# Squares in the direct matrix's buffer, and Pool's first diagonal spread ahead of time, in the second stage of a state-space and mixture-of-experts layer

## The chip, the cores and the metric

The kernel runs on one core of one Trainium2 chip. The metric is the device time of one execution in microseconds (us), and the time told is the median of several runs. The engines are TensorE (PE, with its weight loads as PEld), VectorE (DVE), ScalarE (ACT), GpSimd (Pool), and SyncE (SP), which here does nothing but issue DMAs. Each engine works through its own instructions in order and waits at semaphores for the others.

## What is computed

The layer normalizes x (8 batches of 1024 tokens, 256 channels) and adds to it a recurrent branch and an expert branch.

```python
x = L0_attn_x
xn = _layernorm(x, axis=-1)
x = x + _L0_attn_ref(xn, ...) + _L0_ffn_ref(xn, ...)

# in the recurrent branch, per channel d (512 of them), state of 16:
u = conv4(rmsnorm(xn) @ Win + b_in) + conv_b
def step(hc, u_t):
    hc = jnp.einsum('bdr,drs->bds', hc, A) + u_t[:, :, None] * Bv[None]
    y = jnp.einsum('bds,ds->bd', hc, Cv)
    return (hc, y)
_, ys = jax.lax.scan(step, h0, u)
return ys @ Wout + b_out + xn

# in the expert branch: softmax scores of 16 experts, the best 2 per token
routed = jnp.einsum('bse,bseo->bso', g_topk, xe)     # xe = xn @ Wr[e].T + br[e]
shared = (jnp.einsum('bsd,eod->bso', xn, Ws) + jnp.sum(bs, axis=0)) / N_s
return xn + routed + shared
```

## The kernel before

The program has three stages, one behind the other. The first (`phase1`) normalizes, projects and routes the tokens. The second (`powers_and_experts`, from about 248 to 690 us in the profile) does two unrelated things side by side. The third (`recurrence`) runs the scan with the matrices of the second and sums up.

In the second stage, the **expert work** goes over 144 tiles of 128 routed token rows. For a tile, SP loads the rows (`XE<-rows`), TensorE turns them (`psXE`), ScalarE copies them (`XTE`), TensorE multiplies them by the expert's weights (`psYE`), Pool has gathered the expert's bias into one of six buffers `YE` by an indirect DMA (`bias`, line 885), VectorE adds product and bias (line 1027), and SP stores the sum (`results<-YE`). Pool gathers biases four tiles ahead. The gather for a tile goes into the buffer of the tile six before it, so it waits until that tile's store has landed: during tile u, Pool waits for the landed store of tile u-2.

The **power work** builds powers of the 16x16 state matrices, kept as block-diagonal 128x128 matrices: `Dm` is the direct matrix, `DT` its transposed partner. There are 64 groups of 8 channels. One pass of `body(h)`, of which there are 8, takes two blocks of 4 groups, z=0 and z=1 (the change calls a pass a half batch). One pass has 22 pieces, in this order on every engine (`PIECES`): `first` for z=0 and z=1, six levels each for z=0 and z=1 in turn, then `finish` and the first square of z=0, the same of z=1, and the second and third squares of both in turn. With 18 of the 22 pieces comes one expert tile. The four pieces without one are the first `first`, both `finish`, and the last square. The third square of z=0 has tile 17, the second `first` tile 0 of the next pass.

A level n is 16 matmuls into `psA` from `XR` and `Dm` (line 1074) and 16 into `psB` from `YR` and `DT` (line 1078). ScalarE and VectorE copy the results back, VectorE spreads the next `Dm` and Pool the next `DT` (both line 875: a compact 16-column block is multiplied by the mask `own` to a 128x512 block-diagonal tile). For level 0, `Dm` is spread from the input by VectorE in `start`, and `DT` by Pool in `first`, so that level 0 waits for both. After level 5 of each z, SP stores `Dm` and `YR` (`store_powers`). A square multiplies into `psA` (line 1089); VectorE spreads the result into `DT`, used as scratch here, and turns it into `Dsq` (line 1018), which SP stores and which is the factor of the next square. `start(h+1, 0)` stands behind the third square of z=0 in VectorE's order, and `start(h+1, 1)` behind the last square.

Since the squares use `DT`, Pool's `first` waits for the last turned square of its z (`s_sqd`). It stands in Pool's order behind the bias gather of tile 17.

SP's order in a pass is, per tile, a load of rows for five tiles ahead (it reads a row number from SBUF first) and the store of this tile. Added to these are two loads of input matrices behind level 0, two stores of powers behind level 5, three stores of responses behind the first square, and one store behind each square, for each z.

## Time and profile before

| | us |
|---|---|
| median of 3 runs | 1078.62 (1074.88 to 1081.65) |
| the profiled execution | 1083.44, its span 1081.5 |
| PE busy | 942.8 (87%), mean granted clock 0.944 |
| Pool busy | 662.5 (61%) |
| DVE busy | 604.3 (56%) |
| ACT busy | 477.8 (44%) |

The span is the stretch of the profiled execution from its first to its last instruction, and the 1.9 us between it and the execution's own time lie around it. Shares of busy time are means over three unlike stages. The 7 boundaries between passes of the second stage, near 305, 359, 413, 467, 521, 575 and 630 us, are read in the timelines below.

### The profile page before, as it was taken

The page shows a single profiled execution, that of the slowest core. Times are in us where ns is not written, and L with a number is a line of the kernel's source. Part 1 is how long each engine was busy: PE and PEld are TensorE (multiplying, and loading weights), DVE is VectorE, ACT ScalarE, POOL GpSimd, SP SyncE. Part 2 cuts the span into 40 slices and gives each one's busy share as a digit, 9 for nine tenths or more (in the row PEclk, how much of TensorE's full clock was granted, in tenths as well). Part 3 has the DMA queues.
Part 4 walks back from the last instruction along what each step waited for, and adds up shares of the span by engine and source line. Part 5 has one row for each costly group of instructions (what it writes and reads, how often), then busy time and mean ns, then how long its engine had stood idle before and what let it go on. Part 6 is the DMA issues. An engine that isn't in the chain of part 4 may idle for free. (4 is left out here: it accounts for less than half of the span.)

```text
span 1081.5 us, 27503 instructions
## 1 busy us (share of the span) xinstructions
PE 942.8 (87%) x7693; PEld 692.2 (64%) x7694; DVE 604.3 (56%) x1867; ACT 477.8 (44%) x1423; POOL 662.5 (61%) x623
## 2 busy tenths in 40 slices
PE   5999999906989798979897989499999998899887
PEld 2555445504767676767676767487777775777775
DVE  5798777636755555555555556134445445455554
ACT  4998889901323132313131313123333334666664
POOL 2387877766655655555555554346656664777775
PEclk9999999966999898989898989669999999999999
DMA  6355554395766666666666666956666652777776
GB/s 223 113 176 173 167 162 161 132 340 110 195 196 178 188 175 193 175 189 172 192 177 183 175 189 189 169 147 137 145 165 153 143 132 68 200 204 208 202 210 179
DMA packets 181345, 188.93 MB, mean 175 GB/s; under 512 B 70100, under 2 KB 151140, under 8 KB 180964
## 3 DMA queue, kind: packets, MB, share of 16 engines
q1 hardware_dynamic: 159028, 128.94, 41.1%
q0 software_dynamic: 19200, 52.45, 19.8%
q10 hardware_dynamic: 3056, 6.82, 1.8%
q8 instruction: 27, 0.44, 0.2%
q14 instruction: 34, 0.28, 0.1%
HBM read 109.49 MB, written 78.65 MB: 174 GB/s over the span
## 5 line engine op out<-in xcount | busy, mean ns | idle before, releaser
L885 POOL DMA_INDIRECT YE<-in_br,EB x144 | 144.6, 1004 | 135.8 <-DMA results<-YE 113.4
L1053 PE MATMUL psYE<-W,XTE 128*128 x576 | 165.8, 412 | 8.6 <-issue 2.7
L271 POOL DMA_INDIRECT rows<-XN,posu x128 | 127.5, 996 | 43.9 <-issue 39.1
L1598 POOL DMA_INDIRECT G<-results,pos x128 | 123.2, 963 | 39.5 <-issue 38.7
L1627 PE MATMUL psO<-TM,YT 128*128 128x256 f32 x512 | 123.9, 385 | 15.9 <-DVE O L1690 15.3
L1053 PEld LDWEIGHTS psYE<-W,XTE 128*128 128x128 f32 x576 | 102.3, 198 | 39.4 <-issue 29.0
L311 ACT ACTIVATE U<-psU,scale 64x256 f32<-64x256 f32 x256 | 120.1, 469 | 13.5 <-PE psU L375 10.4
L920 ACT ACTIVATE XR<-psA 128x64 f32<-128x64 f32 x96 | 21.5, 224 | 229.0 <-PE psB L1078 229.0
L375 PE MATMUL psU<-W,XT 128*128 128x512 f32 x256 | 121.3, 596 | 0.0
L1627 PEld LDWEIGHTS psO<-TM,YT 128*128 128x128 f32 x512 | 92.1, 190 | 33.5 <-issue 22.7
L875 POOL TENSOR_TENSOR DT<-XR,own 128x512 f32<-128x512 f32 x80 | 84.4, 1055 | 46.4 <-ACT XR L922 46.0
L1074 PE MATMUL psA<-XR,Dm 128*64 128x64 f32 (+1 forms) x1536 | 72.5, 242 | 35.2 <-POOL DT L875 30.3
L1074 PEld LDWEIGHTS psA<-XR,Dm 128*64 128x64 f32 x1536 | 58.3, 148 | 69.7 <-issue 69.7
L1282 POOL COPY US<-U 128x512 f32 (+1 forms) x64 | 67.1, 1064 | 54.5 <-PE psM L1448 39.7
L1690 DVE SCALAR_TENSOR_TENSOR O<-G,PG,O 128x256 f32<-128x256 f32 x128 | 62.2, 486 | 66.3 <-DMA G<-results,pos 56.0
L1027 DVE TENSOR_TENSOR YE<-psYE,YE 128x256 f32<-128x256 f32 x144 | 60.1, 418 | 65.5 <-PE psYE L1053 65.2
L1652 ACT ACTIVATE YT<-psY,BT 128x128 f32<-128x128 f32 x248 | 70.9, 369 | 56.1 <-PE psY L1616 52.2
L942 ACT ACTIVATE XTE<-psXE 128x256 f32<-128x256 f32 x144 | 55.5, 385 | 87.0 <-PE psXE L1041 86.2
L1448 PE MATMUL psM<-TM,US 64*128 64x80 f32 x1024 | 77.9, 298 | 13.5 <-DMA TM<-responses 13.5
L1404 DVE TENSOR_TENSOR HX<-psSc,HX 128x480 f32<-128x480 f32 (+1 forms) x64 | 36.0, 562 | 96.0 <-PE psSc L1468 96.0
L1291 POOL TENSOR_TENSOR YB<-Yc,own 128x2048 f32<-128x2048 f32 x16 | 57.9, 3621 | 50.0 <-PE psC L1480 50.0
L1041 PE MATMUL psXE<-ident,XE 128*128 128x128 f32 x288 | 63.3, 303 | 27.9 <-DMA XE<-rows 27.9
(184 smaller groups left out, 1723.7 us busy)
## 6 DMA issues: line engine op xcount, KB each, us to landing
XE<-rows SPq DMA_DIRECT2D x144, 128.0 KB
results<-YE SPq DMA_DIRECT2D x144, 128.0 KB
DL<-stash_d SPq DMA_DIRECT2D x16, 1024.0 KB, 5.7
stash_d<-Dsq SPq DMA_DIRECT2D x48, 256.0 KB, 2.7
W<-in_x SPq DMA_DIRECT2D x16, 512.0 KB, 5.5
partial<-W SPq DMA_DIRECT2D x16, 512.0 KB, 3.5
TM<-responses SPq DMA_DIRECT2D x31, 256.0 KB, 6.7
R<-partial SPq DMA_DIRECT2D x62, 128.0 KB
```

Of the source, the lines that this page charges most:

```text
L271: nc.gpsimd.indirect_dma_start(out=rows[:, :], out_offset=bass.IndirectOffsetOnAxis(ap=posu[:, g % RN, r, k:k + 1], axis=0), in_=XN[:, g % ...
L311: last = nc.scalar.activation(U[e * T:(e + 1) * T, 2 * i + h, :], psU[q][h * T:(h + 1) * T, e * D:(e + 1) * D], ACT.Copy, scale=scale[h * ...
L375: last = nc.tensor.matmul(psU[i % 2][:], XT[:, i % 2, k, :], WIN[:, k, :], start=(k == 0), stop=(k == KD - 1))
L875: return eng.tensor_tensor(out.rearrange("p j (c s) -> p j c s", c=CG), compact.unsqueeze(2).to_broadcast([P, GB, CG, NST]), own[:].unsque ...
L885: nc.gpsimd.indirect_dma_start(out=YE[:, i % RY, :], out_offset=None, in_=t["br"], in_offset=bass.IndirectOffsetOnAxis(ap=EB[:, i:i + 1], ...
L1053: last = nc.tensor.matmul(psY[q][:], XTE[:, q, k, :], W[:, k, bass.ds(col, D)], start=(k == 0), stop=(k == KD - 1))
L1074: nc.tensor.matmul(psA[z][c, j, 0:2 * (lo + m) + NST], Dm[z][:, j, c], XR[z][:, j, T - m - lo:T + NST + m + lo], start=True, stop=True)
L1282: nc.gpsimd.tensor_copy(US[:, j, :, :].rearrange("p i (c b) -> p i c b", b=BATCH), src.rearrange("p (b c) i -> p i c b", b=BATCH)).then_in ...
L1448: last = nc.tensor.matmul(psM[j % 2][:, e, i * MW:(i + 1) * MW], US[half, j, i, :], TM[half, q, j, i, :], start=True, stop=True, skip_grou ...
L1598: nc.gpsimd.indirect_dma_start(out=G[:, r, k, :], out_offset=None, in_=results[:, :], in_offset=bass.IndirectOffsetOnAxis(ap=pos[:, k, i:i ...
L1627: last = nc.tensor.matmul(psO[q][:, 0:D], YT[:, q, j, :], WO[:, j, :], start=(j == 0), stop=(j == KI - 1))
L1652: last = nc.scalar.activation(YT[:, q, j, :], psY[q][:, j, :], ACT.Identity, bias=BT[:, 1, j, at(T + 1 - i)])
```

## The change

The squares now spread into `Dm` and turn from there, so that `DT` is no longer touched between level 5 and the next level 0. Pool's `first(k, z)` for the next pass moves to the first square of z in this pass (only `first` of pass 0 stays where it was) and no longer waits for turned squares. VectorE gets two new waits: the first square's spread into `Dm[z]` waits until the stores of the powers, which read `Dm[z]`, have landed (`s_stp`), and `start` waits until the squares turned from `Dm[z]` are done (`s_sqd`). Number, sizes and engines of all other instructions are as they were.

```diff
@@ -890,13 +890,17 @@
                 bias(i)
 
             def body(h):
+                def first(k, z):
+                    if k > 0:
+                        pool.wait_ge(s_lev[z], LEVELS * k)
+                    pool.wait_ge(s_A[z], 32 * (k + 1))
+                    spread(nc.gpsimd, DT[z][:], A1T[:, z, :, :]).then_inc(s_initd[z], 1)
+
                 def power(what, z, n=0):
-                    if what == "first":
-                        if not isinstance(h, int) or h > 0:
-                            pool.wait_ge(s_lev[z], LEVELS * h)
-                            pool.wait_ge(s_sqd[z], 2 * SQUARES * h)
-                        pool.wait_ge(s_A[z], 32 * (h + 1))
-                        spread(nc.gpsimd, DT[z][:], A1T[:, z, :, :]).then_inc(s_initd[z], 1)
+                    if what == "first" and h == 0:
+                        first(0, z)
+                    if what == "sq" and n == 0 and h + 1 < NH:
+                        first(h + 1, z)
                     if what == "level" and n < LEVELS - 1:
                         pool.wait_ge(s_xc[z], LEVELS * h + n + 1)
                         spread(nc.gpsimd, DT[z][:], XR[z][:, :, T:T + NST]).then_inc(s_dt[z], 1)
@@ -958,6 +962,7 @@
                     dve.wait_ge(s_stp[z], 32 * h)
                     dve.wait_ge(s_fin[z], 2 * h)
                     dve.wait_ge(s_sq[z], SQUARES * h)
+                    dve.wait_ge(s_sqd[z], 2 * SQUARES * h)
                 dve.wait_ge(s_A[z], 32 * (h + 1))
                 nc.vector.tensor_copy(XR[z][:, :, T - 1], BZ[:, 0, g])
                 nc.vector.tensor_copy(XR[z][:, :, T + NST], BZ[:, 1, g])
@@ -1011,12 +1016,14 @@
                             dve.wait_ge(s_sts[z][0], 32 * h + 16)
                         elif not isinstance(h, int) or h > 0:
                             dve.wait_ge(s_sts[z][n], (32 - 16 * n) * h)
-                        spread(nc.vector, DT[z][:], psA[z][:, :, spare(0):spare(0) + NST]).then_inc(s_sqd[z], 1)
+                        if n == 0:
+                            dve.wait_ge(s_stp[z], 32 * (h + 1))
+                        spread(nc.vector, Dm[z][:], psA[z][:, :, spare(0):spare(0) + NST]).then_inc(s_sqd[z], 1)
                         if n < SQUARES - 1:
                             nc.vector.tensor_copy(XR[z][:, :, T:T + NST], psA[z][:, :, spare(0):spare(0) + NST]).then_inc(s_sqx[z], 1)
                         dve.wait_ge(s_sqd[z], 2 * (SQUARES * h + n) + 1)
                         nc.vector.transpose(Dsq[z][:, n % 2, :, :].rearrange("p j c -> p (j c)"),
-                                            DT[z][:].rearrange("p j c -> p (j c)")).then_inc(s_sqd[z], 1)
+                                            Dm[z][:].rearrange("p j c -> p (j c)")).then_inc(s_sqd[z], 1)
                     if what == "sq" and z == 0 and n == SQUARES - 1 and not (isinstance(h, int) and h == NH - 1):
                         start(h + 1, 0)
```

Pool's order from the last level of one pass to the second level of the next, before (`YE<-in_br,EB` is a bias gather; the number in `pe_stored` is that of the buffer whose store it waits for; 0 and 1 at names are z):

```order
L885 DMA YE<-in_br,EB 128x256 [waits pe_stored4]
L885 DMA YE<-in_br,EB 128x256 [waits pe_stored5]
L885 DMA YE<-in_br,EB 128x256 [waits pe_stored0]
L885 DMA YE<-in_br,EB 128x256 [waits pe_stored1]
L885 DMA YE<-in_br,EB 128x256 [waits pe_stored2]
L885 DMA YE<-in_br,EB 128x256 [waits pe_stored3]
L875 TENSOR_TENSOR DT0<-A1T,own 128x512 [waits pe_matrices0,pw_square_spread_then_turned0,pw_level0]
L875 TENSOR_TENSOR DT1<-A1T,own 128x512 [waits pe_matrices1,pw_square_spread_then_turned1,pw_level1]
L885 DMA YE<-in_br,EB 128x256 [waits pe_stored4]
L875 TENSOR_TENSOR DT0<-XR0,own 128x512 [waits pw_level_x_copied0]
```

And the same stretch of Pool's order in the changed kernel:

```order
L885 DMA YE<-in_br,EB 128x256 [waits pe_stored4]
L875 TENSOR_TENSOR DT0<-A1T,own 128x512 [waits pe_matrices0,pw_level0]
L885 DMA YE<-in_br,EB 128x256 [waits pe_stored5]
L875 TENSOR_TENSOR DT1<-A1T,own 128x512 [waits pe_matrices1,pw_level1]
L885 DMA YE<-in_br,EB 128x256 [waits pe_stored0]
L885 DMA YE<-in_br,EB 128x256 [waits pe_stored1]
L885 DMA YE<-in_br,EB 128x256 [waits pe_stored2]
L885 DMA YE<-in_br,EB 128x256 [waits pe_stored3]
L885 DMA YE<-in_br,EB 128x256 [waits pe_stored4]
L875 TENSOR_TENSOR DT0<-XR0,own 128x512 [waits pw_level_x_copied0]
```

The two spreads from `A1T` moved ahead by five and four bias gathers. The gathers of tiles 13 to 17 and of the next tile 0 now follow one another with only the second spread between, and the first spread of a level (from `XR0`) stands directly behind the gather of the next pass's tile 0, as it did.

VectorE's first squares in a middle pass, before (`psYE` lines are the expert tiles' additions):

```order
L1007 TENSOR_REDUCE QC<-XR0 128x4
L875 TENSOR_TENSOR DT0<-psA0,own 128x512 [waits pw_squares_stored0_0,pw_squared0]
L1016 COPY XR0<-psA0 128x4x16
...
L1018 STREAM_TRANSPOSE Dsq0<-DT0 128x512 [waits pw_square_spread_then_turned0]
...
L875 TENSOR_TENSOR DT1<-psA1,own 128x512 [waits pw_squares_stored1_0,pw_squared1]
```

And in the changed kernel:

```order
L1012 TENSOR_REDUCE QC<-XR0 128x4
L875 TENSOR_TENSOR Dm0<-psA0,own 128x512 [waits pw_powers_stored0,pw_squares_stored0_0,pw_squared0]
L1023 COPY XR0<-psA0 128x4x16
...
L1025 STREAM_TRANSPOSE Dsq0<-Dm0 128x512 [waits pw_square_spread_then_turned0]
...
L875 TENSOR_TENSOR Dm1<-psA1,own 128x512 [waits pw_powers_stored1,pw_squares_stored1_0,pw_squared1]
```

Nothing moved on VectorE; each first square has one more semaphore to wait for.

## Rows read from the trace of the kernel before

**Rows 1.** Page, part 5: the levels' first products on TensorE.

```profile
L1074 PE MATMUL psA<-XR,Dm 128*64 128x64 f32 (+1 forms) x1536 | 72.5, 242 | 35.2 <-POOL DT L875 30.3
```

**Rows 2.** Windows: us, busy of PE, PEld, DVE, ACT, POOL; clock, DMA share, GB/s.

```profile
456.00:466.00 10.00, 8.59 (x60) 7.72 (x59) 9.05 (x25) 1.59 (x5) 1.90 (x2) 1.00 0.62 191
466.00:476.00 10.00, 6.22 (x73) 5.14 (x73) 3.26 (x16) 0.99 (x7) 6.59 (x6) 0.66 0.72 223
```

**Rows 3.** Timeline of TensorE, first, fourth and seventh boundary: start, us, what, idle before.

```profile
307.54 0.78 PE L1074 MATMUL psA<-XR,Dm 128*64 128x64 f32 x16 [4.37 <-POOL DT L875]
...
463.56 1.03 PE L1053 MATMUL psYE<-W,XTE 128*128 x4
469.78 1.12 PE L1074 MATMUL psA<-XR,Dm 128*64 128x64 f32 x16 [5.19 <-POOL DT L875]
...
472.17 1.91 PE L1053 MATMUL psYE<-W,XTE 128*128 x4
474.01 1.12 PE L1074 MATMUL psA<-XR,Dm 128*64 128x64 f32 x16
...
476.96 0.69 PE L1074 MATMUL psA<-XR,Dm 128*64 128x64 f32 x16
...
479.64 0.69 PE L1074 MATMUL psA<-XR,Dm 128*64 128x64 f32 x16
...
632.98 1.12 PE L1074 MATMUL psA<-XR,Dm 128*64 128x64 f32 x16 [4.94 <-issue]
```

**Rows 4.** Timeline of Pool around the fourth boundary.

```profile
451.57 0.95 POOL L885 DMA_INDIRECT YE<-in_br,EB  x1 [3.71 <-DMA results<-YE]
...
461.78 0.95 POOL L885 DMA_INDIRECT YE<-in_br,EB  x1 [1.85 <-DMA results<-YE]
466.85 1.52 POOL L885 DMA_INDIRECT YE<-in_br,EB  x1 [4.12 <-DMA results<-YE]
468.39 2.06 POOL L875 TENSOR_TENSOR DT<-A1T,own 128x512 f32<-128x512 f32 x2
470.61 0.98 POOL L885 DMA_INDIRECT YE<-in_br,EB  x1 [0.16 <-issue]
```

**Rows 5.** Timeline of VectorE, squares and the start of the next pass.

```profile
451.95 0.69 DVE L875 TENSOR_TENSOR DT<-psA,own 128x512 f32<-128x512 f32 x1 [1.34 <-PE psA L1089]
...
455.44 0.69 DVE L875 TENSOR_TENSOR DT<-psA,own 128x512 f32<-128x512 f32 x1 [1.36 <-PE psA L1089]
...
457.84 0.69 DVE L875 TENSOR_TENSOR DT<-psA,own 128x512 f32<-128x512 f32 x1 [0.51 <-PE psA L1089]
...
463.05 0.13 DVE L962 COPY XR<-BZ 128x4 f32 x1
...
463.64 0.68 DVE L875 TENSOR_TENSOR Dm<-A,own 128x512 f32<-128x512 f32 x1
...
466.86 0.68 DVE L875 TENSOR_TENSOR Dm<-A,own 128x512 f32<-128x512 f32 x1
```

**Rows 6.** Timeline of SP, its DMA issues around the fourth boundary.

```profile
447.70 0.35 SPq L816 DMA_DIRECT2D results<-YE  x1
...
448.95 0.62 SPq L823 DMA_DIRECT2D stash_y<-YR  x1
...
452.50 0.57 SPq L823 DMA_DIRECT2D stash_y<-YR  x1
...
459.36 0.34 SPq L816 DMA_DIRECT2D results<-YE  x1
...
463.75 0.33 SPq L816 DMA_DIRECT2D results<-YE  x1
...
466.29 0.33 SPq L816 DMA_DIRECT2D results<-YE  x1
...
472.55 0.34 SPq L816 DMA_DIRECT2D results<-YE  x1
...
477.94 0.36 SPq L816 DMA_DIRECT2D results<-YE  x1
```

## The prediction

> **What bounds the kernel now.** The change touches the second stage alone, so I read first the page's costliest groups for an idle time that a moved Pool spread could end. The group of the levels' first products has one: 35.2 us of idle TensorE, 30.3 of them ended by Pool's spread of `DT` [rows 1]. The windows of 10 us across one boundary between passes show the same loss from above: TensorE is busy 8.59 us in the window before the boundary, and 6.22 us in the one that holds it, at a granted clock of 0.66 in place of 1.00 [rows 2]. Then the timelines of the single engines around that boundary, the fourth, say what ends last.
>
> On TensorE the last product of the pass ends at 463.56 + 1.03 = 464.59, and level 0 of the next pass begins at 469.78, after 5.19 us idle. The first of the seven boundaries has 4.37 and the last 4.94; all seven together have the 35.2 us [rows 1, 3]. From level to level TensorE takes 479.64 - 476.96 = 2.68 us once it is at speed. The first two steps behind the gap take 4.23 and 2.95, so 1.8 us more: the product in between takes 1.91 against 1.03 for the one ahead of the gap, at the lower of the two clock levels [rows 2, 3]. A boundary thus costs 5.2 + 1.8 = 7.0 us. Behind the first gap TensorE was at the higher level (0.78 against 1.12 for the same products), so that one is its idle time only.
>
> On Pool, both first spreads run at 468.39, 2.06 us for the two, so 1.03 each; the first is done at 469.42, and TensorE starts 0.36 later. Why so late: the gather of tile 17 stands ahead of them in Pool's order and only began at 466.85, after 4.12 us idle, when the store of tile 15 had landed [rows 4]. SP issued that store at 463.75 [rows 6]. The last turned square of z=0, the wait that the change removes, was long done: VectorE's next copies start at 463.05, and its own first spread of `Dm` ends at 464.32 [rows 5]. So the boundary is bound by Pool's place in the order, behind a gather that follows SP's late stores, and less by the semaphore.
>
> **What is removed.** With both spreads at the first squares, level 0 of z=0 needs only VectorE's `Dm`, 464.32, and TensorE's own order, 464.59. The gap of 5.19 goes to about nothing. Level 0 of z=1 needs the second `Dm`, ready at 466.86 + 0.68 = 467.54, against 464.59 + 2.68 = 467.27 by TensorE's order; it starts near 467.65. By TensorE alone the z=0 level 1 would follow at 470.3, against 476.96 now.
>
> **What is late next.** Pool's first spread from `XR0` gates that level 1, and in its order it stands directly behind the gather of the next tile 0. This gather waits for the landed store of tile 16, and SP issues that store at 466.29, being several us behind the additions [rows 6]; nothing in the change makes SP quicker. From issue to the gather's start the trace gives 463.75 to 466.85, 3.10 us; 447.70 to 451.57, 3.87; and 459.36 to 461.78, 2.42 [rows 4, 6]. I take 3.5, toward the upper rows, since the window of the boundary has the higher DMA share, 0.72 against 0.62 [rows 2]. Then come the gather, 0.98, the spread, 1.03, and the 0.36 to TensorE, with 0.02 between: 2.4 us [rows 3, 4]. Level 1 of z=0 starts at 466.29 + 3.5 + 2.4 = 472.2, which is 1.9 later than TensorE could and 4.8 earlier than now.
>
> The same again one level on: level 2 of z=0 stands behind the gather that waits for tile 0's store, issued at 472.55: 472.55 + 3.5 + 2.4 = 478.45, against 472.2 + 5.36 = 477.6 by TensorE. Another 0.9 us is given back. For level 3 the store of tile 2 counts, issued at 477.94 at the latest: 483.8, which is what TensorE needs anyway, 478.45 + 5.36 = 483.8. Before, level 3 came at 476.96 + 2 x 5.36 = 487.7. So **3.9 us** per boundary stay of the 7.0. Seven boundaries: 27.3 us. They differ (the first has no slow stretch to give back, the others up to 1 us more idle), and I leave these offsets against each other.
>
> With the landing at 2.42, the three levels come at 471.1, 477.4 and 482.8, and 4.9 us stay, 34 in all. With 3.87 it is 3.5 and 25. The Trainium skill ("DMA: Bandwidth & Descriptors", section "Anatomy of one DMA — SWDGE (gpsimd) path") fits a DMA of GpSimd's queue by 2.0 us plus its bytes at 436 GB/s; for a 128 KB store that would be 2.3 us, if it held for SP's queue too. The rows above are all longer, so the trace decides against taking it; by that rule level 3 would come at 482.7 and the seven boundaries would give 35 us.
>
> **What is added.** The moved spreads cost Pool the same 1.03 each. The first runs at the first square of z=0, where Pool sat idle for 3.71 us until 451.57 [rows 4]; the second runs behind the following gather, 452.52 to 453.6, some 11 us before its reader. The gathers behind them follow stores, not Pool: the next ones waited 1.85 and 4.12 us. So both cost nothing; without that cover they would cost 1.03 each.
>
> `start` now waits for the turned square just ahead of it. In the trace its copies begin at 463.05 without that. I have no row for the wait; between nothing and 0.2 us, against a cover of 464.59 - 464.32 = 0.27 us in front of level 0 [rows 3, 5]. I take nothing.
>
> The first square's spread now waits until the powers have landed. The later of the two stores is issued at 448.95 for z=0 and at 452.50 for z=1 [rows 6]; the spreads begin at 451.95 and 455.44, with 1.36 and 0.51 us of idle VectorE behind them [rows 5]. By the landings above, 2.42 to 3.87, z=0 would wait 0 to 0.9 us, all of it absorbed by the 1.36, and z=1 would wait 0 to 0.9, of which at most 0.4 passes on to the following squares, the next tiles' additions (queued behind the spread on VectorE) and `start`. These stores move more than a tile's store, so I go near the upper end: 0.3 us in each of the 8 passes, **2.4 us**. This cannot be a gain.
>
> **The sum**: 27.3 - 2.4 = 25 us. The profiled execution would go from 1083.44 to 1058.4. It lies 4.8 above the median of the three runs, 1078.62; carried over to the median, the forecast is 1053.6.
>
> **The rivals.**
>
> First, TensorE alone bounds the boundary: 35.2 idle and six times 1.8 come back, 46, less 2.4: 1035. It takes tile 16's store landed 470.3 - 2.4 - 466.29 = 1.6 us after issue, below every row. Chance 0.08.
>
> Second, the gates on Pool stay nearly as late as the old one. With TensorE running on, row loads, stores of squares and responses come closer together, and if landings stretch to 5.5 us or more, 1.9 us or less per boundary stay: 13 - 2.4 = 11 us, 1068, and 1075 at 6.5 us. For it speaks that the boundary window already has a DMA share of 0.72; against it, that the longest row has 3.87. A measurement of this kernel tells about 1% from no change, some 11 us, so this one reads as no change. Chance 0.11.
>
> Third, slower: the new wait for the stored powers takes the place of the old one. If SP is still behind when level 5 ends, the power stores go out late, VectorE stands at the first square with the additions of tiles 13 and 14 queued behind it, and TensorE's products of the tiles after wait for these. It strikes all 8 passes. Each us beyond 455.44 + 0.51 counts fully: to lose 1% net of the gain, 38 us, it takes 4.8 us a pass, so powers that land 452.50 + 8.2 or later. At 9 us it would be 5.6 a pass, 44 us: 1096. For it: SP is behind by several us at the boundary, and a shorter boundary gives it less time to catch up. Against it: ahead of the squares a tile's store at 447.70 was followed at once by the power stores, so SP was level again then, twelve levels after the boundary. Chance 0.04.
>
> Fourth, the change does not do what it says: Pool's moved spreads come too late for level 0 after all. That would take Pool to be 11 us behind at the squares. It would be 1079. Chance 0.02.
>
> **How the numbers follow.** The forecast has 0.75. Faster by over 1%: the forecast and the first rival, with a little left of the second: 0.84. Within 1%: 0.12. Slower by over 1%: 0.04. The range reaches from a gain of 42 us, close to the first rival, to one of 12: landings of 3.87 and stored powers that cost 1.5 a pass, 25 - 12. That is 1037 to 1067.
>
> **What the new profile would show.** Level 0 behind the boundary starts within 0.5 us of the last product, and Pool's two spreads from `A1T` lie 11 us or more ahead of it. TensorE's granted clock at the boundary stays at or near 1.00. A wait of 1 to 2 us stands at level 1 of z=0 and a shorter one at level 2, both ended by Pool, whose gathers ahead of them were released by `results<-YE`. VectorE's first square of z=1 waits some tenths for the stored powers. Wrong would be the forecast if the wait at level 1 is above 4 us, if it is nil, or if SP's power stores go out more than 1 us after the last level's tile is stored.

## The result: 10 us faster, not 25

| | kernel before | changed kernel |
|---|---|---|
| median of 20 runs | 1081.99 us | 1071.3 us (1066.38 to 1077.91) |
| ratio | | 0.9906, 95% interval 0.9889 to 0.9923 |
| profiled execution, its span | 1083.44, 1081.5 | 1070.42, 1068.6 |

The ratio means 10.2 us (0.94% of 1082). The forecast was 25 us and a time of 1053.6 in a range from 1037 to 1067, so the measured time lies outside the range. Of the 4.3 us by which it does, 3.4 come from the kernel before, whose median of 20 runs is that much above the 1078.62 that the forecast started from; the gain too is below the range's smallest, 10.2 against 12. It is close to what the second rival, the gates that stay late, was to give (11 us).

The profile after first shows where the second stage now waits. In the list of waits over that stage (engine, tile, line, releaser: us in total, times, longest), TensorE's waits for Pool's spreads are down from 30.3 us in 6 waits [rows 1] to 13.2 us in 16, and a wait is there that the kernel before did not have: VectorE for the stored powers, 32.1 us in 15 waits.

```profile
POOL YE L885 <- DMA results<-YE: 138.5, 81, 5.0
...
DVE Dm L875 <- DMA stash_y<-YR: 32.1, 15, 3.6
...
PE psA L1081 <- POOL DT L875: 13.2, 16, 2.0
```

The windows of 10 us around the fifth boundary, with the same columns as before, show no window like that of [rows 2] with a clock of 0.66. The clock still falls in three of the seven, though, behind smaller waits: in the first and seventh behind level 0 of z=0, in the third behind level 2. The last row is from the first:

```profile
503.00:513.00 10.00, 9.06 (x66) 7.89 (x66) 8.94 (x26) 1.54 (x4) 1.91 (x2) 1.00 0.54 163
513.00:523.00 10.00, 7.67 (x114) 5.48 (x111) 5.94 (x22) 2.23 (x12) 5.02 (x5) 1.00 0.78 240
...
308.00:310.00 2.00, 2.00 (x16) 1.26 (x16) 2.00 (x10) 0.00 (x0) 1.56 (x3) 0.50 0.73 178
```

TensorE's timeline at the fifth boundary answers to [rows 3]. The row at 493.72 is level 5 of z=1, the last of its pass; the levels at 512.81, 516.02, 519.23 and 527.34 are level 0 of z=0 and z=1 and levels 1 and 2 of z=0; 532.78 is level 3.

```profile
493.72 0.77 PE L1081 MATMUL psA<-XR,Dm 128*64 128x80 f32 x16
...
511.75 1.13 PE L1060 MATMUL psYE<-W,XTE 128*128 x4 [0.94 <-ACT XTE L946]
512.81 0.69 PE L1081 MATMUL psA<-XR,Dm 128*64 128x64 f32 x16
...
516.02 0.69 PE L1081 MATMUL psA<-XR,Dm 128*64 128x64 f32 x16
...
519.23 0.69 PE L1081 MATMUL psA<-XR,Dm 128*64 128x64 f32 x16 [0.48 <-POOL DT L875]
...
523.06 0.69 PE L1081 MATMUL psA<-XR,Dm 128*64 128x64 f32 x16 [0.61 <-POOL DT L875]
...
527.34 0.69 PE L1081 MATMUL psA<-XR,Dm 128*64 128x64 f32 x16 [1.47 <-POOL DT L875]
...
532.78 0.69 PE L1081 MATMUL psA<-XR,Dm 128*64 128x64 f32 x16
```

Ahead of the slow stretch of the first boundary stands a wait of a kind that the kernel before had at none, for the rows of a tile; the seventh has one of 1.44 us:

```profile
306.52 0.44 PE L1048 MATMUL psXE<-ident,XE 128*128 128x128 f32 x2 [1.29 <-DMA XE<-rows]
```

The gap is gone: level 0 follows the product ahead of it directly. Before, the fourth level 0 came after 5.19 us idle. It is not quite at TensorE's own time, though: the product ahead of it waited 0.94 us for ScalarE's copy of the tile's turned rows, and on the mean of the seven boundaries level 0 stands 18.3 us behind level 5 of z=1, where TensorE's own steps take 17.7 (464.59 - 446.94). At 519.23 a wait of 0.48 for Pool begins a row of three, 0.48, 0.61 and 1.47. The idle times are smaller than what is lost, since TensorE does the tile's turn and product in between: levels 1, 1 (z=1) and 2 stand 3.2, 3.8 and 4.3 us apart in place of 2.68 [rows 3].

Pool answers to [rows 4]:

```profile
496.80 1.06 POOL L875 TENSOR_TENSOR DT<-A1T,own 128x512 f32<-128x512 f32 x1
...
499.03 1.06 POOL L875 TENSOR_TENSOR DT<-A1T,own 128x512 f32<-128x512 f32 x1
...
517.14 0.95 POOL L885 DMA_INDIRECT YE<-in_br,EB  x1 [0.92 <-DMA results<-YE]
518.12 1.06 POOL L875 TENSOR_TENSOR DT<-XR,own 128x512 f32<-128x512 f32 x1
520.84 0.99 POOL L885 DMA_INDIRECT YE<-in_br,EB  x1 [1.66 <-DMA results<-YE]
...
525.21 0.98 POOL L885 DMA_INDIRECT YE<-in_br,EB  x1 [2.30 <-DMA results<-YE]
526.22 1.06 POOL L875 TENSOR_TENSOR DT<-XR,own 128x512 f32<-128x512 f32 x1
```

Both spreads from `A1T` run at 496.80 and 499.03, more than 12 us ahead of level 0. The gather at 517.14 waits for tile 16's store, and the spread for level 1 follows it at 518.12. The gather at 525.21 waits for tile 0's store, and the spread for level 2 follows it at 526.22.

SP answers to [rows 6]; the first row is tile 11's store, 502.95 tile 13's, 514.60 tile 16's and 520.91 tile 0's of the next pass:

```profile
494.49 0.36 SPq L816 DMA_DIRECT2D results<-YE  x1
...
495.74 0.61 SPq L823 DMA_DIRECT2D stash_y<-YR  x1
...
499.05 0.57 SPq L823 DMA_DIRECT2D stash_y<-YR  x1
500.64 0.36 SPq L811 DMA_DIRECT2D XE<-rows  x1
502.95 0.34 SPq L816 DMA_DIRECT2D results<-YE  x1
...
514.60 0.33 SPq L816 DMA_DIRECT2D results<-YE  x1
...
517.04 0.33 SPq L816 DMA_DIRECT2D results<-YE  x1
...
520.91 0.34 SPq L816 DMA_DIRECT2D results<-YE  x1
```

And VectorE answers to [rows 5]; 500.96 and 503.71 are the first squares of z=0 and z=1, 502.33 is the addition of tile 13, 510.43 the first copy of `start`:

```profile
500.96 0.69 DVE L875 TENSOR_TENSOR Dm<-psA,own 128x512 f32<-128x512 f32 x1 [3.53 <-DMA stash_y<-YR]
...
502.33 0.38 DVE L1034 TENSOR_TENSOR YE<-psYE,YE 128x256 f32<-128x256 f32 x1
...
503.71 0.69 DVE L875 TENSOR_TENSOR Dm<-psA,own 128x512 f32<-128x512 f32 x1 [0.68 <-DMA stash_y<-YR]
...
510.43 0.17 DVE L967 COPY XR<-BZ 128x4 f32 x1 [0.31 <-DVE Dsq L1025]
```

The later of the two power stores of z=0 goes out at 495.74 and VectorE's spread begins at 500.96, 5.2 us later. The addition of tile 13 stands behind it in VectorE's order and ends at 502.71. SP had issued its row load at 500.64 and stands until the sum is there, 502.95; without a wait a tile's store follows its load by 0.7 us or less.

Now a measure over all seven boundaries, from level 5 of z=1 to level 3 of z=0 in the next pass, read from the same timelines (493.72 to 532.78 is 39.06 here): 40.50 us on the mean before (39.36 to 41.21), 38.23 after (36.97 to 39.79). By TensorE's own steps it would be about 33.8: 17.7 over the squares to level 0, and 6 x 2.68 for the levels. The stretch from there to the next level 5 grew by 0.2 us. So 2.1 us a boundary are saved, 14.6 in all in the two profiled executions, whose spans differ by 12.9. Spans of single executions are not to be read more finely than this: the third stage, which no edit touches, differs by up to 5.3 us among the profiled executions of this document. The sums over boundaries are therefore given beside them.

### The profile page after: what moved, and what is told of

The parts are those of the page before. It is cut to its first block and busy times, and to the rows that moved or that the text cites. A ratio compares the mean times of both kernels' runs of the same rounds, so it can differ in the third digit from the quotient of the medians.

```text
span 1068.6 us, 27517 instructions
## 1 busy us (share of the span) xinstructions
PE 936.9 (88%) x7693; PEld 683.7 (64%) x7694; DVE 599.8 (56%) x1867; ACT 477.8 (45%) x1423; POOL 664.7 (62%) x623
## 5 line engine op out<-in xcount | busy, mean ns | idle before, releaser
L1060 PE MATMUL psYE<-W,XTE 128*128 x576 | 163.0, 406 | 16.3 <-ACT XTE L946 6.4
L1060 PEld LDWEIGHTS psYE<-W,XTE 128*128 128x128 f32 x576 | 99.4, 192 | 49.2 <-issue 39.3
L311 ACT ACTIVATE U<-psU,scale 64x256 f32<-64x256 f32 x256 | 120.1, 469 | 15.2 <-PE psU L375 12.1
L1455 PE MATMUL psM<-TM,US 64*128 64x80 f32 x1024 | 77.9, 298 | 14.8 <-DMA TM<-responses 14.8
L1081 PEld LDWEIGHTS psA<-XR,Dm 128*64 128x64 f32 x1536 | 55.4, 140 | 50.5 <-issue 35.4
L368 PE MATMUL psS<-WS,XT 128*128 128x272 f32 x256 | 76.3, 421 | 8.0 <-ACT XT L303 5.2
```

What stands on the lines that cost most here:

```text
L311: last = nc.scalar.activation(U[e * T:(e + 1) * T, 2 * i + h, :], psU[q][h * T:(h + 1) * T, e * D:(e + 1) * D], ACT.Copy, scale=scale[h * ...
L368: last = nc.tensor.matmul(psS[i % 2][:, 0:D + NE], XT[:, i % 2, k, :], WS[:, k, :], start=(k == 0), stop=(k == KD - 1))
L1060: last = nc.tensor.matmul(psY[q][:], XTE[:, q, k, :], W[:, k, bass.ds(col, D)], start=(k == 0), stop=(k == KD - 1))
L1455: last = nc.tensor.matmul(psM[j % 2][:, e, i * MW:(i + 1) * MW], US[half, j, i, :], TM[half, q, j, i, :], start=True, stop=True, skip_grou ...
```

## The experiments

Two theories stood at the start. Theory A: the new wait for the stored powers delays VectorE, through the addition of tile 13 also SP, and, since SP works off a backlog during the squares, every later store and each gate on Pool. Theory B: that wait lies beside idle time, and the gates are late only because stores take longer to land. A third, theory S, came from the first results: SP's queue is what paces the boundary, with or without the change. All ratios are to the kernel before on the same chip, with their 95% intervals. The edits are shortened to the lines that matter. "Over the boundaries" means the seven stretches from level 5 of z=1 to level 3 of z=0 in one profiled execution.

**first_scratch**: the wait for the powers taken away by another buffer.

```diff
+if n == 0 and h > 0:
+    dve.wait_ge(s_sts[z][1], 16 * h)
-if n == 0:
+if n == 1:
     dve.wait_ge(s_stp[z], 32 * (h + 1))
+scratch = Dsq[z][:, 1, :, :] if n == 0 else Dm[z][:]
-spread(nc.vector, Dm[z][:], psA[z]...)
+spread(nc.vector, scratch, psA[z]...)
```

> The changed kernel, but the first square of each z spreads into the free second half of Dsq instead of Dm, so it does not wait for the stored powers; the second and third squares use Dm as in the change, and Pool's early spreads stay. Theory A (the new wait for the stored powers holds VectorE about 2 us at the first square, with it the addition and SP's store of tile 13, and because SP works without a pause through the squares, every later store and so every gate on Pool behind the boundary comes about 1.5 us later): the 1.5 us a boundary come back, 10 us over the changed kernel's 1071, so about 1061 and a ratio to the kernel before of 0.981; the time from tile 11's store to tile 0's store on SP falls from 27.2 to about 25 us. Theory B (that wait lies beside idle time and the gates are late only because stores land later than 3.5 us): no change against the changed kernel, ratio 0.990 to 0.992.

Measured: 0.9836 (0.981 to 0.9862), 1064.8 us. The list of waits has no entry for stored powers any more, and TensorE still waits for Pool:

```profile
PE psA L1084 <- POOL DT L875: 11.0, 17, 1.4
```

On SP, tiles 11, 13 and the next tile 0 are stored here, in the fifth boundary again:

```profile
490.53 0.36 SPq L816 DMA_DIRECT2D results<-YE  x1
...
497.79 0.34 SPq L816 DMA_DIRECT2D results<-YE  x1
...
516.14 0.34 SPq L816 DMA_DIRECT2D results<-YE  x1
```

Tile 13's store comes 7.3 us behind tile 11's, against 8.5 in the changed kernel; on the mean of seven passes 7.16 against 7.84, and 6.93 before. Tile 0's comes 24.90 behind on the mean, against 25.49 and 24.77. Theory A holds in sign and place: the wait costs 0.7% of the time, 7.6 us. It moves SP by 0.6 to 0.7 us a pass, not by 1.5: the pass from which 1.5 was read was the one with the latest store of tile 13. The 7.6 us are a difference of two ratios, and by their intervals can be 4 to 11; in the two profiled executions the boundaries and the levels between them differ by 5.4.

**before_wait**: the wait alone, in the kernel before.

```diff
+if n == 0:
+    dve.wait_ge(s_stp[z], 32 * (h + 1))
 spread(nc.vector, DT[z][:], psA[z]...)
```

> The kernel before with one line added: VectorE's first square waits for the stored powers, although it still spreads into DT. Nothing else of the change. Theory A: the wait costs what it costs in the changed kernel, SP's stores in the squares come 1.5 us later, and the gather in front of Pool's first spreads with them: 7 x 1.5 = 10 us slower, ratio 1.010. Theory B: the wait is covered here too, ratio 0.998 to 1.002.

Measured: 1.0036 (1.0015 to 1.0057), 1086.8 against 1082.47 us. So the wait costs about 4 us by itself and not 10; the lower end of the interval still reaches into theory B's bounds. SP's stores of tile 13 and the next tile 0 come 0.6 and 0.45 us later than before on the mean, about as in the changed kernel. Where the 4 us go is not shown: in the profiled executions the boundaries and the levels between them take 389.4 us with the wait and without it, and the difference of the spans lies in the third stage. The old gap is still there, in the fifth boundary at 5.55 in place of 4.94:

```profile
523.37 1.12 PE L1076 MATMUL psA<-XR,Dm 128*64 128x64 f32 x16 [5.55 <-POOL DT L875]
```

**dm_only**: the first square waits for `Dm`'s store alone.

```diff
-dma_start(stash_d..., Dm[z][:]).then_inc(s_stp[z], 16)
+dma_start(stash_d..., Dm[z][:]).then_inc((s_clear, s_c)[z], 16)
-    dve.wait_ge(s_stp[z], 32 * (h + 1))
+    dve.wait_ge((s_clear, s_c)[z], (4, 16)[z] + 16 * (h + 1))
```

> The changed kernel, with the first square waiting only for the store of Dm, which it overwrites, and no longer for the store of YR issued 0.54 us behind it. Theory A: VectorE starts the first square earlier by at least the 0.54 us between the two issues, 4 us in all over 7 boundaries, ratio 0.987; if it is YR's store, in rows of 256 bytes, that lands late (5 us where a tile's store takes 3 to 4), nearly as good as no wait, ratio 0.982. Theory B: no change, 0.990 to 0.992.

Measured: 0.9845 (0.9819 to 0.9871), 1066.0 us. The interval leaves out the changed kernel's 0.9906, takes in first_scratch's 0.9836, and just reaches 0.987. The wait itself is 25.3 us in 14 waits, where the changed kernel has 32.1 in 15:

```profile
DVE Dm L876 <- DMA stash_d<-Dm: 25.3, 14, 2.7
```

Before, each first square had 1.35 us of idle time in front of it [rows 5]. What is beyond that is 32.1 - 15 x 1.35 = 11.9 us in the changed kernel and 25.3 - 14 x 1.35 = 6.4 here. Half of the extra idle time went, and by the medians 0.6 of the 0.7% that it costs. The trace does not show the way: in it tile 0's store comes 25.48 us behind tile 11's, as in the changed kernel, but this execution took 1068.5 us, the longest of the six.

**stores_early**: the power stores issued ahead of the piece's row load and tile store.

```diff
 def late(n):
-    if piece[0] == "level" and piece[2] == LEVELS - 1:
-        store_powers(h, piece[1])
+def power(what, z, n=0):
+    if what == "level" and n == LEVELS - 1:
+        store_powers(h, z)
```

> The changed kernel, with SP issuing the two power stores of a level 5 ahead of that piece's row load and tile store instead of behind them. Theory A (the late landing of the powers holds VectorE and through it SP): the powers go out about 1.5 us earlier, the wait at the first squares falls from 2 to below 1 us beyond the old idle time, ratio 0.985. Against it: the store of tiles 11 and 12 goes out 1.1 us later, and if that counts as much on Pool, no change, 0.990.

Measured: 0.9818 (0.9789 to 0.9848), 1062.5 us, a little better than expected. The wait for the powers is down from 32.1 to 6.5 us:

```profile
DVE Dm L877 <- DMA stash_y<-YR: 6.5, 3, 3.4
```

**scratch_early**: both of these edits together.

```diff
+scratch = Dsq[z][:, 1, :, :] if n == 0 else Dm[z][:]    # as in first_scratch
-        store_powers(h, piece[1])                       # in late, behind load and store
+        store_powers(h, z)                              # in power, ahead of them
```

> first_scratch (no wait for the powers) with the power stores issued ahead of the tile's load and store, as in stores_early. stores_early came out at 0.982, first_scratch at 0.984. If stores_early gained only by ending the wait for the powers, this comes out as these two, 0.981 to 0.984; if the earlier place in SP's order is worth something of its own, below 0.979.

Measured: 0.9865 (0.9833 to 0.9897), 1067.1 us. It is not below 0.979, so the early place in SP's order is worth nothing of its own; it may cost something where there is no wait to end. The interval overlaps those of stores_early and first_scratch at its lower end.

**lead3**: the gathers three tiles ahead instead of four, in the changed kernel.

```diff
-LEAD = 4
+LEAD = 3
```

> The changed kernel with Pool's bias gathers three tiles ahead instead of four, so that in tile u Pool waits for the store of tile u-3 and not u-2. If Pool's gathers are what delays levels 1 and 2 behind the boundary (theories A and B alike): those gates open one tile, 2 to 4 us, earlier, the step from level 1 to level 2 of z=0 falls from 7.7 to about 5.4 us, and some 2.5 us a boundary come back, 17 us, ratio 0.975. Rival C (levels behind the boundary are slow because rows for the tiles arrive late, or VectorE is late): ratio as the changed kernel, 0.990, since neither is touched; and a loss, if gathers three tiles ahead arrive too late for VectorE's additions, ratio above 0.995.

Measured: 0.9875 (0.9844 to 0.9907), 1069.4 us. Theories A and B missed with 0.975; rival C's time came, but not for its reason alone. The gates opened: TensorE's waits for Pool no longer stand in the list. Yet only about 3 us of the expected 17 came, and the interval still holds the changed kernel's 0.9906. In place of Pool, these waits grew (the second row holds one wait of 26.7 at the stage's start, in the changed kernel 26.6; without it 7.5 us in 8 waits, against 4.7 in 4 there):

```profile
DVE Dm L875 <- DMA stash_y<-YR: 36.6, 15, 5.2
...
PE psXE L1048 <- DMA XE<-rows: 34.2, 9, 26.7
```

Rows for the tiles and stored powers are both SP's work. That led to theory S. It is not all that took the gain back: over the boundaries TensorE's waits for VectorE's `Dm` are up from 2.4 to 6.9 us, and those for rows and ScalarE's copies of them from 9.4 to 11.5. What happens to `Dm` is shown at before_act_lead3.

**scratch_lead3**: the same in first_scratch.

```diff
-LEAD = 4
+LEAD = 3    # on top of first_scratch
```

> first_scratch with gathers three tiles ahead instead of four. If Pool's gates alone were left (landing of the stores), the levels behind the boundary run at 2.7 us each and a pass takes 47.5 us: ratio 0.962. Theory S: SP still needs its 48 to 50 us a pass, rows for the tiles then arrive late in place of the gathers, TensorE waits for XE: 0.976 to 0.984, with the waits for rows up.

Measured: 0.9767 (0.9735 to 0.98), 1057.0 us. That is theory S's end of the expectation, far from 0.962. The waits for rows, which were to go up, did not: over the boundaries those for rows and their copies are 10.2 us against 10.5 in first_scratch. Those for VectorE's `Dm` went from 3.2 to 6.5.

**before_lead3**: the constant alone, in the kernel before.

```diff
-LEAD = 4
+LEAD = 3    # in the kernel before
```

> The kernel before with gathers three tiles ahead instead of four and nothing of the change. If the old gap was Pool's place behind the gather of tile 17, as the prediction read it, that gather now waits for tile 14's store, issued 4.4 us earlier; the first spread can run when the last square of z=0 is turned, near 463.2 in the shown pass, the gap of 5 us falls to below 1 and the kernel gains about what the change gains without its wait for the powers: ratio 0.982. If the gap was the semaphore of the turned squares itself: ratio 0.998 to 1.002.

Measured: 0.9868 (0.9834 to 0.9901), 1066.7 us. The prediction's reading of the old gap holds: without any edit of the change the gap of the fifth boundary falls from 4.94 to 1.18 us. A second wait, now for VectorE, takes part of it back, so that it gives 14 of the 20 us expected:

```profile
507.51 0.69 PE L1074 MATMUL psA<-XR,Dm 128*64 128x64 f32 x16 [1.18 <-POOL DT L875]
...
511.77 0.69 PE L1074 MATMUL psA<-XR,Dm 128*64 128x64 f32 x16 [1.54 <-DVE Dm L875]
```

One changed constant gives as much as the whole change (0.9868 against 0.9906, with intervals that overlap).

**act_responses**: the changed kernel, with the three response stores behind each first square issued by ScalarE.

```diff
-    if piece[0] == "sq" and piece[2] == 0:          # SP
-        store_responses(h, piece[1])
+    if what == "sq" and n == 0:                     # ScalarE
+        store_responses(h, z)                       # nc.scalar.dma_start
```

> The changed kernel as it is, wait for the stored powers included, with the response stores issued by ScalarE as in scratch_act. Theory S: the same 25 us less, as far as the wait for the powers does not take their place: 1046 to 1050, ratio 0.968. If the wait for the powers costs only through SP's delayed queue (and no more on TensorE), this comes out equal to scratch_act, 0.960. Theory P: as the change, 0.990.

Measured: 0.9716 (0.9685 to 0.9748), 1050.6 us. TensorE's waits for Pool are down from 13.2 to 2.5 us, while VectorE waits for the powers as long as ever:

```profile
DVE Dm L862 <- DMA stash_y<-YR: 35.4, 15, 5.1
...
PE psA L1081 <- POOL DT L862: 2.5, 4, 1.1
```

The levels behind the fifth boundary now run at TensorE's pace:

```profile
500.71 0.69 PE L1081 MATMUL psA<-XR,Dm 128*64 128x64 f32 x16 [0.44 <-DVE Dm L862]
...
503.85 0.69 PE L1081 MATMUL psA<-XR,Dm 128*64 128x64 f32 x16 [0.19 <-DVE Dm L862]
...
506.68 0.69 PE L1081 MATMUL psA<-XR,Dm 128*64 128x64 f32 x16
...
509.36 0.69 PE L1081 MATMUL psA<-XR,Dm 128*64 128x64 f32 x16
...
512.01 0.69 PE L1081 MATMUL psA<-XR,Dm 128*64 128x64 f32 x16
```

ScalarE issues the three stores beside its own activations, 0.28 to 0.40 us each:

```profile
486.63 0.28 ACTq L911 DMA_DIRECT2D responses<-KT  x1
...
487.00 0.29 ACTq L911 DMA_DIRECT2D offsets<-KT  x1
...
487.45 0.40 ACTq L914 DMA_DIRECT2D stash_q<-QG  x1
```

Tile 0's store comes 23.1 us behind tile 11's on the mean, against 25.5, and level 3 comes 35.9 us behind level 5, against 38.2. It is the earlier issue that helps and not a quicker landing: from issue to gather tile 16's store now takes 3.6 us on the mean, where it took 2.6.

**scratch_act**: first_scratch with the same move.

```diff
+scratch = Dsq[z][:, 1, :, :] if n == 0 else Dm[z][:]    # as in first_scratch
-        store_responses(h, piece[1])                    # SP
+        store_responses(h, z)                           # ScalarE
```

> first_scratch (first square spread into the free half of Dsq, no wait for the stored powers), and the three response stores behind each first square are issued by ScalarE instead of SP. Theory S (what is left of the loss is SP's queue: from tile 11's store to tile 3's of the next pass it issues without a pause, and the stores that open Pool's gates follow its pace): the six issues take SP 5 us a pass, tile 0's store comes about 20.5 instead of 25.5 us after tile 11's, the gates open in time, TensorE goes at its own pace of about 47.5 us a pass instead of 51.2, 25 us less than first_scratch: 1040, ratio 0.960. Theory P (Pool's own pairs of gather and spread, 2.1 us each, or the landing times set the pace): as first_scratch, 0.982 to 0.985.

Measured: 0.9719 (0.9672 to 0.9767), 1051.8 us, about half of the 25 us expected over first_scratch. It is the same as act_responses, within about 6 us either way. So with SP relieved, no price of the wait for the powers is seen, although it is 35.4 us long; that fits a price paid in SP's time. It does not prove it, since scratch_act has a loss of its own: over the boundaries TensorE waits 11.9 us for VectorE's `Dm`, and 5.8 in act_responses.

**act_one**: only one of the three stores moved.

```diff
-sp.dma_start(stash_q[at(k), :, :]..., QG[:, z, :, :]...)           # SP
+nc.scalar.dma_start(stash_q[at(k), :, :]..., QG[:, z, :, :]...)    # ScalarE
```

> The changed kernel with one of the three response stores (that of QG) on ScalarE instead of all three. A dose for theory S: if SP's queue is the bound, a third of the issues gives about a third of the 21 us that act_responses gave over the changed kernel: 7 us, ratio 0.984. If it was ScalarE's queue as such, or the place of the small rows of the other two stores, nothing or nearly all: 0.990 or 0.972.

Measured: 0.985 (0.9825 to 0.9875), 1064.9 us. One third of the issues gives 6 of the 20.5 us. The dose fits the queue.

**act_early**: act_responses with the power stores early.

```diff
-        store_responses(h, piece[1])    # SP
+        store_responses(h, z)           # ScalarE
-        store_powers(h, piece[1])       # in late, behind load and store
+        store_powers(h, z)              # in power, ahead of them
```

> The changed kernel with the response stores on ScalarE and the power stores early. act_responses equalled scratch_act, so with SP relieved the wait for the powers cost nothing; then this too comes out at 0.970 to 0.973. If the wait still costs through VectorE, 3 to 5 us less: 0.967.

Measured: 0.9797 (0.9766 to 0.9827), 1057.7 us. Slower than act_responses by 0.8%, which neither expectation had. The early place puts tile 11's and 12's stores behind the powers, 1.7 and 1.4 us later. The boundaries are 2.4 us longer in sum, with waits for VectorE's `Dm` of 12.1 us in place of 5.8 and none for Pool. The profiled execution is 6.4 us longer, so most of the loss lies outside the boundaries, and its cause is open.

**act_lead3**: act_responses with `LEAD = 3`.

```diff
-LEAD = 4
+LEAD = 3    # on top of act_responses
```

> The changed kernel with the response stores on ScalarE (act_responses) and gathers three tiles ahead. In act_responses a pass takes 48.4 to 50.9 us against 47.3 by TensorE alone. If what is left is Pool's gates, they open one tile earlier and a pass takes 47.5 us: 10 us less than act_responses, ratio 0.962. If SP's rows or VectorE's addition waiting for a late gather take their place: as act_responses, 0.970 to 0.973.

Measured: 0.9732 (0.9692 to 0.9772), 1050.8 us, the same as act_responses. Once SP is relieved, opening Pool's gates earlier gives nothing on balance: over the boundaries the waits for Pool, 2.5 us, are gone, and those for VectorE's `Dm` are up from 5.8 to 10.0.

**before_act** and **before_act_lead3**: the move to ScalarE in the kernel before, alone and with `LEAD = 3`.

```diff
-        store_responses(h, piece[1])    # SP
+        store_responses(h, z)           # ScalarE
-LEAD = 4
+LEAD = 3                                # before_act_lead3 only
```

> The kernel before with nothing of the change, but with the response stores issued by ScalarE instead of SP. Theory S (SP's queue paces what opens Pool's gates, at the old gap too): tile 15's store is issued about 12.5 instead of 16 us after tile 11's, the gather of tile 17 and with it both first spreads come 3 us earlier, the gap of 5 us falls to 2 and the stretch at the low clock mostly goes: 25 to 30 us less, ratio 0.975. If only the place of the spreads in Pool's order mattered, or the semaphore of the turned squares: ratio 0.998 to 1.002.

> The kernel before with the response stores on ScalarE and gathers three tiles ahead, nothing of the change. If with these two the gates on Pool are open, the change's own edits add nothing more and this comes out with act_lead3, 0.960 to 0.965. If the semaphore of the turned squares then holds the first spreads (the last square of z=0 is turned some 1.5 us ahead of TensorE's level 0, that of z=1 at about the same time as its own level 0 could start), this is 1 to 1.5 us a boundary slower than act_lead3, 0.970.

Measured: before_act 0.9787 (0.9758 to 0.9817), 1058.1 us; before_act_lead3 0.9856 (0.9825 to 0.9887), 1065.4 us. The first agrees with theory S: twice as much as the change gave, with none of its edits. Against act_responses, 0.9716, the change is worth another 0.7% on top of it. The second missed both expectations: three tiles ahead is worse than four there, by 7 us.

The traces show where. Pool's gate is open, but TensorE waits for VectorE's `Dm` at level 0 of z=1 instead; the first row is TensorE's, with the lower clock again, the other two are VectorE's spread and Pool's spread beside it, in the fifth boundary of before_act_lead3:

```profile
512.27 1.12 PE L1074 MATMUL psA<-XR,Dm 128*64 128x64 f32 x16 [2.75 <-DVE Dm L862]
...
509.94 2.27 DVE L862 TENSOR_TENSOR Dm<-A,own 128x512 f32<-128x512 f32 x1
...
510.59 1.06 POOL L862 TENSOR_TENSOR DT<-XR,own 128x512 f32<-128x512 f32 x1
```

The same spread on VectorE took 0.68 us before [rows 5]. It takes 2.27 or 2.28 in five of the seven boundaries here, and in one in before_act. Between level 0 and level 3 TensorE waits 15.9 us for it in all, against 1.4, and the boundaries take 264.0 us against 258.3. So one gate was exchanged for another. In before_lead3 it is the same spread that makes the second wait. What in Pool's work beside it holds VectorE up, no run here separates.

## Why the prediction was wrong, by its steps

**The gap and what bound it: right.** Level 0 follows the last product, the spreads lie more than 12 us ahead of their reader, and before_lead3 shows that Pool's place behind the gather of tile 17 was the cause. No level 0 behind a boundary has more than 0.5 us of idle time in front of it. The clock did not stay at 1.00 at every boundary, as was forecast: in three of the seven a product takes 1.8 to 2.1 us in place of 1.1, and the level behind it 1.12 in place of 0.69.

**The first gate behind it: right in time, in part by luck.** Level 1 of z=0 was to stand 25.3 us behind level 5 (472.2 - 446.94); it does so on the mean of the seven, 25.5 here (519.23 - 493.72). But tile 16's store took only 2.3 to 2.8 us to its gather, mean 2.6, not 3.5, SP issued it 0.7 us later, and TensorE itself came late. So the wait of 1 to 2 us that was to stand there is nil to 0.5 us, and the larger waits are at level 1 of z=1 and level 2 of z=0, up to 2.0 and 1.9.

**What comes back at a boundary: the term that failed most.** The sum had 27.3 us for it. Its second gate was mis-sized: tile 0's store was given 3.5 us like the others, and took 3.7 to 5.3 from issue to gather in the six boundaries where Pool waited for it, mean 4.2 (520.91 to 525.21 here). It also went out 0.7 us later than before, 25.49 behind tile 11's store for 24.77. Level 2 stands 32.6 us behind level 5, where 31.5 was forecast (478.45 - 446.94), and level 3 38.2 for 36.9. And one wait was put at nothing without a reason: over the boundaries TensorE waits 12.6 us for Pool, but also 9.4 us for the tiles' rows (3.4) and for ScalarE's copies of them (6.0). The waits for rows bring the lower clock with them at two boundaries and a wait of 1.91 for Pool at a third; first_scratch has none of these slow stretches.

In first_scratch, where only this term of the forecast is at work, the ratio gives 1082.5 x 0.0164 = 17.7 us (15 to 21 by its interval) where 27.3 were forecast: 9.6 us of the miss. Its trace divides them. Level 3 comes 0.3 us later behind level 5 than forecast, 2.1 us in seven boundaries. The fourth boundary had been taken for the mean one, 40.8 where the mean is 40.50: 1.8 us. The levels 3 to 5 take 3.4 us longer in the eight passes than before, which the forecast had at nothing. The remaining 2.3 lie outside these stretches and are not explained.

**The wait for the stored powers: the other term that failed.** Two things were wrong in it. The landing was bounded by tile stores, 2.42 to 3.87 us; the powers of z=0 took 3.5 to 5.6 from the issue of the later store, mean 4.7 over the 8 passes. And I let VectorE's own idle time of 1.36 us absorb the wait at z=0, and counted at z=1 only what passes on to VectorE's next work. The engine behind was SP, which is already behind from tile 14 to the end of the pass: the 0.9 us by which tile 13's store is later than in the kernel before are still 0.7 at tile 0's. The step charged 2.4 us. It cost 7.6 (first_scratch against the change, 4 to 11 by the intervals): 5.2 us of the miss. The two parts make up the 14.8 us between 25 and 10.2; they do so by the way they are computed, and are no proof of each other.

**"Nothing in the change makes SP quicker"** was true, and the conclusion drawn was too narrow: something in it made SP slower. SP's delay of several us stood in the prediction as a given number and not as the bound. act_responses (20 us more than the change), act_one (a third of it) and before_act (23 us without the change) show that SP's queue set the pace of the boundary.

**The rivals.** The second one, gates that stay late, had the time right, for a reason that was half right: it asked for landings of 5.5 us or more at all gates, and got 4.2 at one, with a later SP. The third, slower by the stored powers, named the mechanism of that cost and the chain through tile 13's addition, but gave it a price only from 4.8 us a pass on: as a case apart, where it was a term of the sum. The sentence against it, that SP was level again when it stored the powers, was true in the trace after too (494.49 store of tile 11, 495.74 the powers) and did not matter. The range's smallest gain was 25 for landings of 3.87 less 12 for powers at 1.5 us a pass (which is 13, written as 12). The powers cost less than those 12; the range failed because the boundaries gave 17.7 and not 25.

The queue behind the miss is shown by before_act, act_responses and act_one. What stays above TensorE's own pace in act_responses (35.9 against about 33.8 a boundary) can be read from its trace: over the seven boundaries TensorE waits 5.8 us for VectorE's `Dm`, 2.5 for Pool and 1.3 for others, and 4.3 without a releaser that the profile shows, 2.0 a boundary together. Open are most of act_early's loss, what in Pool's work stretches VectorE's spread, and the 2.3 us above.

## The fastest version

act_responses, at 0.9716 of the kernel before and 0.981 of the changed kernel, is the fastest that was run, level with scratch_act and act_lead3. Its diff to the changed kernel is the move of six DMA issues a pass to ScalarE.

## What to carry to other kernels

Before a wait is charged to the engine that waits, follow what stands behind it to the first queue that is already behind, here the engine that issues the DMAs: the slack of the waiting engine did not hide it there. When an engine is "several us behind", add up its own work over one pass before costing anything that it opens; if the sum is near the period, move its issues elsewhere before reordering the others. A landing time taken from one transfer is no bound for a larger one, or for one queued behind two others. And when a gate is opened earlier, look at what the engines then do at the same time: here VectorE's spread met Pool's and took three times as long.

## What was not expected of the hardware

Stores of the same size, 128 KB, landed very unequally by their place in the pass: from issue to the gather that waits for it 2.6 us on the mean for tile 16 and 4.2 for tile 0, which is issued behind two stores of squares of 256 KB. The Trainium skill ("DMA: Bandwidth & Descriptors", section "Anatomy of one DMA — SWDGE (gpsimd) path") fits a DMA of GpSimd's queue by a fixed 2.0 us plus the bytes at 436 GB/s; carried over to these stores of SP's, that is an estimate of 2.3 us. The shortest of tile 16's, 2.3, agree with it, and tile 0's do not. That the squares' stores ahead of it are the reason is not shown. SP needed about 1.9 us for a tile's load and store when nothing held it. Three DMA issues cost ScalarE 0.28, 0.29 and 0.40 us and lay beside its activations, while taking them off SP was worth 20 us of the whole.

VectorE's instructions of `start` (the copies and spreads that open a pass) can take far longer beside Pool: 2.27 us for a spread of 0.68, 1.04 for a copy of 0.13. In the second stage of all the profiled executions 59 VectorE instructions took over 0.6 us more than is usual for their kind, and every one of them overlapped a spread on Pool; most that overlap one keep their time (118 of 130 in before_act_lead3). What decides it is not shown.
